# Context pieces as unbroken 1 MB blocks in memory, in place of halves of padded rows

## The edit

In memory a pair's keys were one array of 128 rows, a row for each partition: 16384 bytes of keys and 256 bytes of padding, so that rows stood 16640 bytes apart; a piece was the first or the second half of every row. Now each pair is stored as two arrays, one for each piece, of 128 rows of 8192 bytes without padding. A piece of 1 MB is one unbroken block; a piece of the last pair is half of each row of such a block, 4096 bytes at a distance of 8192. The array is made on the host, before the launch. What lands in K is the same, and so are the issues, their sizes, their order and their waits.

```diff
-ROW_PAD = 64
...
             def context_rows(i, first, n):
+                part, at = divmod(first, EC // PARTS)
                 row = 2 * KMAIN
-                return d["ctx"][i][:, first * row:(first + n) * row].rearrange("p (e c n) -> p e c n", c=2, n=KMAIN)
+                return d["ctx"][i][part][:, at * row:(at + n) * row].rearrange("p (e c n) -> p e c n", c=2, n=KMAIN)
...
-        "ctx": np.pad(keys[:, :, :KMAIN].transpose(0, 4, 3, 1, 2).reshape(PAIRS, P, EC * 2 * KMAIN), ((0, 0), (0, 0), (0, ROW_PAD))),
+        "ctx": np.ascontiguousarray(keys[:, :, :KMAIN].reshape(PAIRS, 2, KMAIN, PARTS, EC // PARTS, P).transpose(0, 3, 5, 4, 1, 2)).reshape(
+            PAIRS, PARTS, P, EC // PARTS * 2 * KMAIN),
```

## What the kernel has to compute

```python
C_q = Q @ Wq_d                       # Q = layernorm(x); 1024 -> 128
C_kv = K @ Wkv_d                     # K = context; 1024 -> 64
CqWqk = (C_q @ W_qk).reshape(b, n, H, LKV)
scores = jnp.einsum('bnhl,bkl->bhnk', CqWqk, C_kv) / sqrt(LKV)
attn = jax.nn.softmax(scores, axis=-1)
V_up = (C_kv @ Wv_u).reshape(b, nkv, H, HD)
out = jnp.einsum('bhnk,bkhd->bnhd', attn, V_up)
```

## The kernel as it stood

| | before |
|---|---|
| time, median of 2 runs | 289.74 us (289.4 to 290.08) |
| time of the profiled execution | 288.89 us |
| its span on the slowest core | 287.1 us (cores: 283.0 to 287.1) |
| TensorE matmul busy | 248.9 us (87%) |
| VectorE busy / ScalarE busy | 106.6 us (37%) / 80.5 us (28%) |
| moved by DMA | 75.66 MB, mean 264 GB/s |
| HBM read | 74.27 MB |

### Its profile

How to read it: one execution, slowest core, us unless ns; L and a number is a source line. 1 busy time by engine, 2 the same in 40 slices (tenths; PEclk the granted TensorE clock), 3 DMA queues, 4 the chain that set the end, 5 groups by cost and what they waited for, 6 DMA issues and landing times.

```text
span 287.1 us, 5301 instructions; the slowest of 8 cores (283.0 to 287.1 us)
## 1 busy us (share of the span) xinstructions
PE 248.9 (87%) x2117; PEld 167.1 (58%) x2117; DVE 106.6 (37%) x320; ACT 80.5 (28%) x215; POOL 29.2 (10%) x99
## 2 busy tenths in 40 slices
PE   0389999997998979899996988999799899899794
PEld 0378566554555645555664545656455699898551
DVE  0613112411142332114222442412163438858743
ACT  1104122121121212112211221213122157757351
POOL 7200000000000000000000013500000410000020
PEclk9999999999799999999999999999999989999999
DMA  6999999999999999999999999999999600000003
GB/s 148 308 322 349 295 350 333 338 349 338 344 336 331 341 338 331 338 345 329 340 340 346 344 338 339 333 338 336 334 305 312 219 1 2 0 2 1 2 0 146
DMA packets 12856, 75.66 MB, mean 264 GB/s; under 512 B 1696, under 2 KB 2080, under 8 KB 4896
## 3 DMA queue, kind: packets, MB, share of 16 engines
q1 hardware_dynamic: 12832, 75.32, 78.8%
HBM read 74.27 MB, written 1.05 MB: 262 GB/s over the span
## 4 chain that ended last, share of the span: by engine, by line
DMA 48%; PE 41%; DVE 6%; ACT 2%; issue 1%; POOL 0%; SPq 0%; DVEq 0%; ACTq 0%
DMA K<-ctx 45%; PE CT_PS L994 16%; DMA X<-x 3%; PE S_PS L1016 3%; PE S_PS L1200 2%; PE CT_PS L1098 2%; PE CTX_PS L1047 1%; PE S_PS L1062 1%; PE GEN_PS L1200 1%; DVE K L649 1%; PE C_PS L1021 1%; PE GEN_PS L1069 1%; PE PT_PS L1029 1%; PE S_PS L1105 1%; PE S_PS L987 1%
## 5 line engine op out<-in xcount | busy, mean ns | idle before, releaser
L994 PE MATMUL CT_PS<-K,WKV 128*64 128x256 f32 x1024 | 124.7, 386 | 17.1 <-DMA K<-ctx 16.5
L994 PEld LDWEIGHTS CT_PS<-K,WKV 128*64 128x64 f32 x1024 | 72.2, 137 | 51.4 <-issue 17.4
L474 DVE TENSOR_REDUCE NEGMAX<-S_PS 128x1 f32<-128x257 f32 x32 | 13.5, 421 | 91.0 <-PE S_PS L1016 91.0
L820 ACT ACTIVATE PR<-S_PS,NEGMAX 128x257 f32<-128x257 f32 x32 | 15.3, 477 | 104.2 <-DVE NEGMAX L474 104.2
L813 ACT COPY CT<-CT_PS 128x256 f32<-128x256 f32 x32 | 12.0, 374 | 48.7 <-PE CT_PS L994 48.7
L399 POOL COPY PL<-PR 128x1 f32<-128x1 f32 x32 | 5.9, 184 | 180.6 <-DVE PR L484 180.6
L1016 PE MATMUL S_PS<-CT,QB 128*128 128x257 f32 x64 | 22.2, 429 | 0.1
L491 DVE TENSOR_TENSOR PD<-PT_PS,CONSTS 32x512 f32<-32x512 f32 x8 | 5.4, 679 | 30.1 <-PE PT_PS L1036 30.1
L1016 PEld LDWEIGHTS S_PS<-CT,QB 128*128 128x128 f32 x64 | 9.8, 194 | 10.0 <-issue 9.6
L1047 PE MATMUL CTX_PS<-PT,C 128*64 128x64 f32 x256 | 14.5, 234 | 0.0
L1029 PE MATMUL PT_PS<-CONSTS,PR 128*128 128x128 f32 x64 | 14.0, 301 | 0.0
(11 more groups left out here) (250 smaller groups left out, 283.0 us busy)
## 6 DMA issues: line engine op xcount, KB each, us to landing
K<-ctx SPq DMA_DIRECT2D x62, 1024.0 KB, 27.4
K<-ctx SPq DMA_DIRECT2D x4, 512.0 KB, 26.4
X<-x SPq DMA_DIRECT2D x2, 512.0 KB, 7.1
out<-XN SPq DMA_DIRECT2D x4, 256.0 KB, 2.4
WA<-wa SPq DMA_DIRECT2D x1, 784.0 KB, 30.1
TAPB<-taps SPq DMA_DIRECT2D x1, 616.0 KB, 17.4
WQ<-wq SPq DMA_DIRECT2D x1, 512.0 KB, 8.6
WQK<-wqk SPq DMA_DIRECT2D x1, 512.0 KB, 10.0
```

Source lines behind the costliest of these rows:

```text
L474: V.reduce_max(NEGMAX[:, i % 2:i % 2 + 1], S_PS[i % 2][:, 0:NKV], AX.X, negate=True).then_inc(max_made, 1)
L820: A.activation(PR[:, i % 2, :], S_PS[i % 2][:, 0:NKV], ACT.Exp, bias=NEGMAX[:, one], scale=1.0, accum_out=SUMS[:, one]).then_inc(exp_made, 1)
L994: last = mm(CT_PS[i % 2][c * LKV:(c + 1) * LKV, 0:KMAIN], WKV[:, e, :], K[:, i % SLOTS, e, c, :], start=e == 0, stop=e == EC - 1)
```

## A guess before measuring

The prediction took the stream of context to bound the kernel from 10 to 185 us. Its one term, about 67 MB or some 200 us at 337 GB/s, would shorten by 3 us, giving 287 us, between 278 and 295.

## Timing with the edit

Run time went up by 0.65%.

| | before | after |
|---|---|---|
| time, median | 288.51 us (37 runs, 286.77 to 290.12) | 290.24 us (38 runs, 288.99 to 300.77) |
| ratio | | 1.0065, 95% interval 1.0049 to 1.0081 |
| profiled execution / its span | 288.89 / 287.1 us | 290.08 / 288.2 us |
| spans of the cores | 283.0 to 287.1 us | 286.5 to 288.2 us |
| PE busy | 248.9 us | 249.8 us |

The change made the kernel slower by 0.65%, which is 1.9 us of 288.5 (the medians in the table differ by 1.7 us; the mean spans of the 8 cores in the two profiled executions, 285.4 and 287.4 us, differ by 1.9). The same bytes are read, and the engines do the same work.

The account below looks back on a forecast made before the run.

Parts of the forecast that it names:

- What bounds the kernel: From 10 to 185 us the stream of context binds, DMA share 1.00 at 333 to 340 GB/s, with TensorE close behind.
- The stream ends last, so a change of it reaches the end whole: At the end of the context stream: the expected gain of 2 to 4 us shows in full in the kernel's time.
- the order of the reads helps slightly, 1 to 2% of the rate, 2 to 4 us: In the context stream: reads 8 KB apart forming one block raise the rate slightly, called 3 us faster.
- The forecast of 287 us, 278 to 295: Whole kernel: 287 us, with chances 0.33 faster by over 2%, 0.49 within 2%, 0.18 slower.
- A mean rate as the only term: Whole context stream: the sum is one term, about 67 MB at 337 GB/s, some 200 us.
- The way to the other side: Context reads: rows exactly 8 KB apart may make engines meet in memory; 5% lower rate, 10 us, about 300 us; slower 0.18.
- The ceiling of 16.5 us of waiting: TensorE's waits for context: the most a faster stream can give before TensorE binds, near 273 us; not expected.

## Review

### Why the prediction was wrong

**What bounds the kernel: right.** It was said that the stream of context sets the time from 10 to 185 us, with the DMA share at 1.00. Nothing but addresses was changed, and the end moved by 1.9 us (mean of the cores, 285.4 to 287.4 us) as the last context did by 1.8 us; TensorE's matmuls waited 18.7 us for context in place of 16.5 (mean of the cores). The Trainium skill, HBM Reference, section Specifications (TRN2), gives about 358 GB/s as the share of a core when both cores of a pair stream. The trace stays under that: windows of 35 us on one core show 333 to 340 GB/s before and 330 to 344 after, about 94% of it.

**The stream ends last, so a change of it reaches the end whole: right.** From the last landing to the end the cores take 66.7 us before and 66.9 us after.

**The failed step: "the order of the reads helps slightly, 1 to 2% of the rate, 2 to 4 us".** No row stood behind it. It took the unbroken block as the part of the change that matters, when the part that matters is the padding that went with it. The main cause of the measured 0.65% is the loss of the 256 bytes of padding behind each row, which had set the rows of a piece 16640 bytes apart and made each pair begin 32 KB further on against the multiples of 1 MB than the pair before. With the padding alone taken out of the old layout, pieces still being halves of rows, the kernel took 1.0071 of the time before (1.0045 to 1.0098), the whole loss. With the changed kernel's pieces still stored apart but their rows put 16640 bytes apart again, it took 1.0011 (0.9986 to 1.0037), on the chip where the change itself took 1.0076 (1.0047 to 1.0106); on another chip the same layout took 1.0022 (0.9997 to 1.0046). The unbroken block by itself gives nothing that these intervals show: it took 1.0065 and 1.0076, the halves of unpadded rows 1.0071.

**The forecast of 287 us, 278 to 295.** The 290.24 us lie inside it and within 2%, but that is owed to the smallness of the effect: the forecast was 3 us faster, and the kernel became 1.9 us slower.

**A mean rate as the only term: the wrong quantity.** The sum was the stream's bytes over its GB/s. From 10 to 185 us that rate stayed (336.4 and 336.5 GB/s, mean of the cores), and of the last 1 MB piece the middle of its 16 parts landed even 0.5 us earlier (209.4 to 208.9 us). But a piece is used when its last part is there, and that came 1.6 us later (211.9 to 213.5 us). On one chip the last part came at 217.4 us without padding and at 215.0 us with rows 16640 bytes apart, while the middle one stood at 212.2 and 212.0 us. The loss need not take this form alone: with only the padding taken out of the old layout the last part was 2.8 us behind the middle one, against 2.5 us in the kernel before, and both came later (210.1 and 212.9 us; 209.4 and 211.9 us in the kernel before, profiled apart from it).

**The way to the other side: right in sign, too large in size.** It was named that rows at a power of two might make engines meet in the same part of memory, for a rate lower by 5% and 10 us. What came was 1.9 us, at the same rate up to 185 us. That the padding is the cause is shown. That it works through the spacing of the rows inside a piece is likely but not shown by itself, and that engines meet somewhere in the memory is only argued, since no run sees where in the memory a read waits.

**The ceiling of 16.5 us of waiting** was not put to the test: no layout here made the stream faster than before.

Left open: how much of the padding's work is the spacing of the rows and how much the shift of 32 KB from block to block, since every layout that won back most of the loss has both. With the old rows and the shift taken away the kernel took 1.0031 (0.9997 to 1.0065); with rows of 8 KB and a shift of only 16 KB, 1.0057 (1.0026 to 1.0087). Also open is why 256 bytes behind rows of 8 KB bring back only about two thirds of the loss in the ratio (1.0025 against 1.0076; in the mean of the cores, 0.76 us left of 1.72) and 128 bytes less (1.0046 where the loss was about 1.006 to 1.007).

### What to carry to other kernels

Padding between the rows of an array in memory can be doing work that no line of the kernel shows: before tidying it into unbroken blocks, take out the padding alone and time that. For a load that all 16 engines share, read the landing time of the last part, and not the GB/s: the mean rate was the same to 0.1% here while the last part was 1.6 us late. With effects under 1%, compare kernels on one chip; here the kernel before took 289.0, 291.7 and 292.4 us on three chips. And when padding is put back to test it, keep apart what it does to the rows and what it does to the distance between blocks.

### What the runs showed of the hardware that was not expected

The time of reads of whole rows of 8 KB still depends on where the rows stand. Unbroken blocks (1.0065, 1.0076), blocks with 16 KB between them (1.0057) and rows 16384 bytes apart read by halves (1.0071) were all slower than the kernel before, with rows 16640 bytes apart. Pieces stored apart with rows 16640 bytes apart measured 1.0022 and 1.0011, and the old rows with pairs 3 MB apart 1.0031, none of them told from 1 by its interval. The Trainium skill, DMA: Bandwidth & Descriptors, section Latency and other measured facts, advises for large powers of two to pad the pitch by a few KiB or to lay tiles out contiguously, and reports that 192 bytes of padding did not help at a pitch of 4 MiB. At the pitches of 8 and 16 KB of this case the measurement differs: contiguous tiles were the slower layout, and 256 bytes a row took the ratio from 1.0076 to 1.0025.

The 16 parts of a piece land further and further apart along the stream: the spread from the first to the last grew from 1.6 to 4.6 us over 62 pieces before, and from 1.2 to 6.6 us after.
